# Attention groups: the product with V for both query halves after each key tile

## The diff under test

Before, after each run of four scores and four maxima (`h`, with `a = h % 2`) one product is done, that of query half `a`. After it, nothing is done where `a` is 0, and the products of half 0 and half 1 follow each other where `a` is 1. The number of matmuls, their operands and the semaphores are unchanged. The two calls left after the last group stay as they were.

```diff
                     if g == 0 and h == 2:
                         pe.wait_ge(r1_ready, NU)
-                    if kt > 0:
-                        gather(i, c, kt - 1, a)
-                    elif g > 0:
-                        gather(i, c - 1, KT - 1, a)
+                    for half in range(2 * a):
+                        if kt > 0:
+                            gather(i, c, kt - 1, half)
+                        elif g > 0:
+                            gather(i, c - 1, KT - 1, half)
```

## The computation

```python
def _L1_attn_ref(x, w_q, w_k, w_v, w_o):
    HIDDEN = 512
    HEADS = 32
    D_K = HIDDEN // HEADS
    B, S, _ = x.shape

    def proj(w):
        y = jnp.einsum('bsd,ed->bse', x, w)
        return y.reshape(B, S, HEADS, D_K).transpose(0, 2, 1, 3)
    q, k, v = (proj(w_q), proj(w_k), proj(w_v))
    scores = jnp.einsum('bhqd,bhkd->bhqk', q, k) / jnp.sqrt(jnp.float32(D_K))
    attn = jax.nn.softmax(scores, axis=-1)
    out = jnp.einsum('bhqk,bhkd->bhqd', attn, v)
    out = out.transpose(0, 2, 1, 3).reshape(B, S, HIDDEN)
    return jnp.einsum('bse,oe->bso', out, w_o)
```

## The kernel as it stood

| | before |
|---|---|
| median of three runs | 1752.1 us (1746.79 to 1753.17) |
| span of the profiled execution | 1743.3 us |
| TensorE (PE) busy | 1601.1 us, 92% |
| VectorE (DVE) busy | 1086.5 us, 62% |
| ScalarE (ACT) busy | 818.5 us, 47% |
| GpSimd (POOL) busy | 350.0 us, 20% |
| 900 to 1000 us: PE, DVE, ACT busy; granted clock | 98.64, 86.90, 73.07 us; 1.00 |
| 1200 to 1300 us: PE, DVE, ACT busy; granted clock | 93.58, 46.02, 80.71 us; 1.00 |

### One profiled run, no edit

How to read it: one execution, slowest core, us unless ns; L and a number is a source line. 1 busy time by engine, 2 the same in 40 slices (tenths; PEclk the granted TensorE clock), 3 DMA queues, 4 the chain that set the end, 5 groups by cost and what they waited for, 6 DMA issues and landing times.

```text
span 1743.3 us, 24942 instructions
## 1 busy us (share of the span) xinstructions
PE 1601.1 (92%) x7476; PEld 790.7 (45%) x7476; DVE 1086.5 (62%) x1821; ACT 818.5 (47%) x1456; POOL 350.0 (20%) x247
## 2 busy tenths in 40 slices
PE   4777788998999999999999999999988999999996
PEld 2444455443575222222222222222224688888885
DVE  6734455433787888878888888888516623333333
ACT  1333222134354777767767767777880222222221
POOL 6344310021010666666620000000000000000000
PEclk8888689999999999999999999999999999999998
DMA  8000020139863443444433322223056500101010
GB/s 265 6 6 6 0 73 1 48 110 266 209 218 136 92 89 81 96 103 93 93 69 57 56 45 44 46 47 49 8 134 169 156 1 1 49 0 48 0 49 25
DMA packets 101061, 132.72 MB, mean 76 GB/s; under 512 B 14048, under 2 KB 55648, under 8 KB 100896
## 3 DMA queue, kind: packets, MB, share of 16 engines
q1 hardware_dynamic: 93880, 105.64, 25.2%
q0 software_dynamic: 6912, 25.17, 4.9%
q10 hardware_dynamic: 136, 0.28, 0.1%
HBM read 92.52 MB, written 38.54 MB: 75 GB/s over the span
## 4 chain that ended last, share of the span: by engine, by line
PE 76%; issue 8%; DVE 7%; POOL 3%; ACT 2%; DMA 2%; SPq 1%; DVEq 0%; POOLq 0%; ACTq 0%
PE psum L1441 14%; PE psum L1318 14%; PE psum L1431 12%; PE psum L1501 10%; PE psum L1514 5%; PE psum L1307 3%; PE psum L1480 2%; PE psum L1360 2%; PE psum L1263 2%; PE psum L1351 1%; PE psum L1349 1%; PE psum L1350 1%; PE psum L1266 1%; POOL rstd L553 1%; ACT probs L747 1%
## 5 line engine op out<-in xcount | busy, mean ns | idle before, releaser
L1006 DVE TENSOR_REDUCE mx<-psum 128x1 f32<-128x512 f32 x1024 | 639.7, 684 | 143.4 <-PE psum L1318 141.9
L747 ACT ACTIVATE probs<-psum 128x512 f32<-128x512 f32 x1024 | 531.8, 602 | 197.9 <-PE psum L1431 197.7
L1318 PE MATMUL psum<-kst,qst 96*128 96x512 bf16 x1024 | 386.1, 384 | 26.9 <-DVE nml L1020 8.9
L1431 PE MATMUL psum<-qst,kst 98*128 98x512 bf16 x1024 | 384.2, 383 | 7.2 <-ACT probs L747 6.5
L1441 PE MATMUL psum<-probs,vg 128*32 128x512 f32 x2048 | 273.6, 607 | 0.1
L1318 PEld LDWEIGHTS psum<-kst,qst 96*128 96x128 bf16 x1024 | 97.7, 97 | 359.4 <-DVE mx L1006 273.9
L1501 PE MATMUL psum<-x3h,tern_sb 128*128 (+1 forms) x512 | 199.3, 389 | 0.8 <-DVE x3l L1139 0.8
L1501 PE MATMUL psum<-x3l,tern_sb 128*128 (+1 forms) x512 | 199.2, 389 | 0.0
L625 POOL TENSOR_TENSOR rstd<-varr,mhalf 128x4 f32<-128x4 f32 x8 | 8.1, 1014 | 844.3 <-DVE varr L1126 844.3
L1168 DVE SCALAR_TENSOR_TENSOR hid<-psum,pc,sg 128x512 f32<-128x512 f32 x64 | 48.1, 751 | 176.5 <-ACT sg L779 176.5
L1431 PEld LDWEIGHTS psum<-qst,kst 98*128 98x128 bf16 x1024 | 98.6, 98 | 104.2 <-ACT probs L747 42.9
(11 more groups left out here) (196 smaller groups left out, 1705.8 us busy)
## 6 DMA issues: line engine op xcount, KB each, us to landing
wabs<-tern POOLq DMA_DIRECT2D x24, 512.0 KB, 4.7
qk_dram<-parts SPq DMA_DIRECT2D x16, 768.0 KB, 3.5
qst<-qk_dram SPq DMA_DIRECT2D x96, 128.0 KB, 4.3
kst<-qk_dram SPq DMA_DIRECT2D x96, 128.0 KB, 7.1
wraw<-tern POOLq DMA_DIRECT2D x24, 512.0 KB, 3.8
v_dram<-vpad SPq DMA_DIRECT2D x16, 512.0 KB, 3.7
vg<-v_dram SPq DMA_DIRECT2D x16, 512.0 KB, 5.9
x1t<-x_feat SPq DMA_DIRECT2D x4, 1024.0 KB, 11.4
```

Source lines behind the costliest of these rows:

```text
L747: nc.scalar.activation(probs[n % (2 * GH)][:, a * HALF:a * HALF + HALF], psum[:, score_bank(c, e), :], ACT.Exp, scale=DK ** -0.5).then_inc ...
L1006: nc.vector.tensor_reduce(mx[c % 2][:, j, qt, a:a + 1], psum[:, max_bank(c, m), :], AX.X, ALU.max).then_inc(mx_read, 2)
L1318: mm(psum[:, max_bank(c, m), :], qst[c % 3][0:SR, j, P * qt:P * qt + P], kst[c % 3][0:SR, j, a * HALF:a * HALF + HALF], start=True, stop=T ...
L1431: mm(psum[:, score_bank(c, e), :], kst[c % 3][0:SR + 2, j, P * kt:P * kt + P], qst[c % 3][0:SR + 2, j, a * HALF:a * HALF + HALF], start=Tr ...
```

## Expected

VectorE was taken to set the pace through TensorE's order in the attention groups, ScalarE in the last. Key tiles cost 64 to 81 us, group starts return 4 us: +60 to +77 us, taken as +66 us, 1818 us (range 1792 to 1838 us).

## On the chip

Change in run time: +1.6%.

The changed kernel takes 1772.9 us (median of four; 1769.11 to 1787.19) against 1749.4 us (median of the three executions in the table of the kernel before and one more; 1740.36 to 1753.17). The ratio over all these runs is 1.0158, with a 95% interval of 1.0103 to 1.0212. Timed once more, in turn with the kernel before, the ratio was 1.0205 (1.0167 to 1.0242). It is slower, by about 28 to 36 us by the two ratios (the two medians of the first comparison lie 23.5 us apart); 1818 us had been predicted, in a range from 1792 us. Both intervals lie above 1, and both reach across 1.02, so whether the loss is more or less than 2% isn't settled.

A forecast was written before the change was run, and what follows sets the result against it.

The forecast's parts named there:

- Direction and mechanism of the loss: Attention groups: with the queue no deeper, the second product's added 0.86 to 1.0 us falls wholly on VectorE.
- Who set the pace before: Attention groups before: VectorE paces through TensorE's order, four reduces in 2.48 us plus 0.36 us idle, 2.84 us per half.
- The sum: Key tile in the attention groups: from 5.68 us to 6.18 to 6.32 us, 0.50 to 0.64 us longer.
- Eight reduces: VectorE's reduce work in one key tile of the attention groups, taken as 4.96 us.
- The gap: VectorE, per key tile: one gap of 1.22 to 1.36 us replaces two of 0.36 us.
- the 127 key tiles: Whole kernel: about 127 key tiles, each 0.50 to 0.64 us longer, cost 64 to 81 us.
- the +66 us forecast: Whole kernel: net loss taken as +66 us, from a sum of +60 to +77 us.
- the last groups: Groups without maxima, ScalarE pacing: 0.33 + 0.86 us idle against 0.66 us, 0.53 us more per key tile.
- The start of a group: Output copy and product no longer in neighbouring halves: perhaps 0.3 us saved for each of 16 groups, 4 us.
- The strongest rival: Attention groups: even-half slack and saved matmul switches keep queues full, about 1720 us; faster by over 0.5% given 0.05.

## Afterwards

### Why the prediction was wrong in size, and right in direction

**The main cause.** The changed kernel is slower because two products in a row block TensorE for 1.85 us while VectorE has only 1.19 us of maxima left to reduce. VectorE idles 1.16 us at each key tile and then needs 4.87 us for its eight reduces, 6.03 us in all, where the kernel before needed 2 x 2.85 = 5.70 us. With each reduce cut to 256 of its 512 columns, the changed kernel's key tile fell from 6.02 to 5.51 us and the kernel from 1772.9 to 1723.0 us. The same cut in the kernel before left its half at 2.85 us and moved the kernel by 0.3%, within the noise (1738.5 against 1743.1 us, ratio 0.9935 to 1.0002). So the loss goes through VectorE, and only in the changed kernel.

**Direction and mechanism of the loss: right.** The prediction said that the second product's time falls wholly on VectorE, since three banks of maxima are no more than before, and gave a gap of 1.22 to 1.36 us; it is 1.16 us. With the pair moved to the even half, so that no product came later than before the change, the gap was 1.16 us again: it is the length of the block that counts, not that one product comes later.

**Who set the pace before: wrong.** The prediction had VectorE set the pace in the kernel before, and counted 0.36 us gained in the half that loses its product. The half was TensorE's own sum: a product of 1.00 us, seven steps of 0.22 us between the eight other matmuls, and 0.31 us to the next product, 2.85 us, with no wait between. VectorE's 0.36 us was slack: with reduces 0.74 us shorter per half the slack became 1.11 us and the half stayed. The number hid the slip: 2 x 2.84 us read from VectorE's rows is the 5.70 us of TensorE's steps, as the period is the same whoever sets the pace. That this base came out right was luck. What the change did was to hand the pace from TensorE to VectorE.

The busy share can't tell: from 900 to 1000 us TensorE is busy 98.64 us before, with 555 matmul records, and 98.46 us after, with 531 and a wait for VectorE ahead of four of the eight maxima of a key tile. The Trainium skill, "Perfetto Trace Analysis", section "Identifying the Most-Contended Engine", says that the busy share of matmuls is a poor measure of how close TensorE is to its limit; this trace agrees. The steps between starts do tell. The Trainium skill, "TensorE: Matmul & The Clock Gate", section "Wait — 56ns, not 53.3ns?", gives 215.7 ns from start to start for 512 columns at 2.4 GHz and 426.7 ns at 1.2 GHz. This case agrees: the steps are 0.22 us in the kernel before, and 0.43 us in the kernel with the pair moved to the even half, where the granted clock had fallen.

**The sum: 0.57 us per key tile forecast, about 0.33 us measured.** This is the step that put the forecast outside what was measured. The prediction took a key tile after the change as 6.18 to 6.32 us, from two runs of four reduces and the gap; it is 6.03 us. Two terms were too large:

- Eight reduces were taken as twice a run of four, 4.96 us. A run of four is three steps of 0.60 us and one last record of 0.69 us; one run of eight is 4.87 us. Joining two runs drops one such tail: 0.09 us.
- The gap is 1.16 us and not 1.29 us in the middle of the forecast: 0.13 us. The pair blocks for 1.85 us, the low end of the forecast 1.86 to 2.0 us, so the second product adds 0.85 us; and VectorE's queue at the product's start is longer, 1.19 against 1.13 us.

Over the 127 key tiles that the prediction counted, 0.24 us each is about 30 us, as much as lies between the +66 us forecast and the +36 us of the attention groups.

In the last groups, where ScalarE sets the pace, the key tile went from 2 x 2.40 to 5.21 us, 0.41 us more, where 0.53 us was forecast. The gap of 1.19 us came out as forecast; the run of eight exponentials took 4.03 us and not 2 x 2.06.

**The start of a group: too small.** The prediction set 0.3 us per group against the loss, for the copy of the output. A steady group went from 46.75 to 48.84 us, 2.09 us (the ten ordinary intervals average 2.24 us); eight key tiles at 0.33 us would be 2.64 us, so about 0.4 to 0.55 us a group comes back. Part is the copy of the output, which in the kernel before made one half 3.10 us instead of 2.85 us, 0.25 us. The rest is the transpose of the maxima, which the prediction left out: there the half lasted 3.78 us before (960.64 to 964.42), 0.93 us over its norm, and the key tile 6.64 us after (966.47 to 973.11), 0.62 us over its own.

**The total.** From the first to the last copy of the output the two first traces differ by 35.9 us (731.4 against 695.5 us). Ten ordinary intervals account for 22.4 us of it, the three in which the loop over three groups starts its next turn for 6.6 us, and the last two, without maxima, for 6.9 us. When the changed kernel was traced again, unaltered, it took 728.1 us, 32.7 us more than before: 22.4, 4.7 and 5.6 us. The two traces of the changed kernel differ where the granted clock fell for a few us: between the first and the last copy four times in the first, twice in the second, and once in the kernel before. So a few us of the 35.9 us are these falls and not the key tiles, and why there were more of them than before the change isn't shown. The whole kernel differed by 1.58%, 28 us, in the first comparison and 2.05%, 36 us, in the repeat. The rest goes with the clock granted in the stages ahead, which the change doesn't touch: over the first 240 us it was 0.83 in the trace before and 0.87 in the trace after, and the score matmuls began at 553.1 and 542.7 us. The kernel before with short reduces in the groups after the first also began early, at 546.1 us, and the unaltered changed kernel, run again, at 556.4 us. Over the six traces the mean granted clock of the first 240 us and the start of the score matmuls go together: 0.87 with 542.7 and 546.1 us, 0.85 with 547.3 us, 0.80 to 0.83 with 552.3 to 556.4 us. So the early start is not the change's; that the clock brings it about is the likely reading, which no run tested.

**The strongest rival** of the prediction was that slack and saved switches between kinds of matmul win and the kernel falls to 1720 us. It named something real: 16 steps of 0.218 us, 0.09 us more at the switch to the pair and 1.85 us are 5.43 us of TensorE per key tile, 0.27 us less than the 5.70 us before. It stays hidden while VectorE needs 6.03 us; with short reduces in both, the changed kernel was about 14 to 16 us faster than the kernel before (1723.0 against 1736.6 or 1738.5 us).

### What to carry to other kernels

Before batching work on an engine that feeds others in a fixed order, set the block's length against the work queued in its consumers' buffers: what exceeds it (here 1.85 us, 0.5 us to restart, against 1.19 us) is a gap at the consumer once per block. Then add the gap to the consumer's own work for a period and compare: here 6.03 us against the feeder's 5.43 us, a loss although the batch is itself cheaper. With shorter reduces the gap was even longer, 2.0 us, and cost nothing. Find the pacer from the steps between starts and from a change of the suspect's cost, not from busy shares: an idle gap of 0.36 us at the consumer can be slack. When runs of an instruction are joined or split, count steps and one last record, not the run's length per piece.

### What was unexpected of the hardware

- Two fp32 products with V in a row block TensorE for 1.85 us and one for 1.00 us, so the second adds 0.85 us.
- In the kernel with the pair moved to the even half, a TensorE stop of 0.94 us and another of 0.50 us, with the maxima's transpose in the middle of a group, were followed by matmul steps of 0.43 us and a pair of 2.64 us in place of 1.92 us (granted clock 0.62 from 946 to 950.4 us). The groups in which the clock fell were about 1.6 us longer than those in which it stayed. Stops and falls together, moving the pair by one half cost the kernel another 28 to 37 us (1809.8 us, against 1782.2 and 1772.9 us in the changed kernel's two timings).
- The same stages ahead of attention, unaltered, took 542.7 to 556.4 us over six traces, the less the higher the clock granted in their first 240 us (0.87 to 0.80). These 13.7 us compare with 28 to 36 us for the change itself.
